# Expert tiles added straight into the residual, and a reordered attention end, in an eight-phase transformer kernel

## The edit

In the order of time:

1. x0's end: the next table's load goes behind the last copy of xnT; the three fillers there go (they stay in x1). In x1, unit 7's exponential goes between the two copies of unit 6, and `sum_values(6, 0)` ahead of `turn_powers(7, 0)`.
2. In x1 the subtraction of units 0 and 7 goes from POOL to DVE.
3. Tree: x1's scores(0) are issued ahead of the tree's last but one product, the table load ahead of the squares of ctx.
4. The turn of the ctx rows goes to the end of the expert layer, the projections to k and v to the start of the slot stage, where nine fillers take the place of 26. ScalarE copies all three.
5. Expert layer: four up-projection banks for the first pair, 3 fillers in place of 15, the second pair's weights turned ahead of its shared product, ScalarE's and TensorE's orders rewritten.
6. Gated: nine pieces of experts in place of eight half-sequences; DVE adds four experts of each sequence, times their gates, straight into x (16 instructions), ScalarE scales the other four (16), POOL adds these (9), TensorE adds 5 tiles in place of 16. The best two are found by max8 and max_index. Pair 0's statistics lie between the takes of the last sequence.
7. x3: the masks are prepared by DVE during the slots, the scale goes into the copy of xnT, masking and minimum work in PSUM, the weights stay undivided, and the division goes into the add. 37 fillers in place of 60.
8. Mix: the shift's factors are multiplied into the weights by POOL at the slots' end, key and receptance are two accumulated matmuls each, receptance and value come out with tokens on the partitions, so that nothing is turned back. 29 fillers in place of 42.

The diff, cut to its core:

```diff
+            if i in (0, self.UNITS - 1):
+                dve.wait_ge(buf.largest_ready, self.unit(i) + 1)
+                dve.wait_ge(buf.below_ready, self.unit(i))
+                nc.vector.tensor_tensor(out=below, in0=below, in1=bc(largest, 3, KEYS),
+                                        op=ALU.subtract).then_inc(buf.below_ready, 1)
...
-        chip.keep_clock(pe, 3, self.SCORES)
-        turn_powers(7, 0)
-        sum_values(6, 0)
+        if self.follows:
+            chip.keep_clock(pe, 3, self.SCORES)
+            sum_values(6, 0)
+            turn_powers(7, 0)
+        else:
+            turn_powers(7, 0)
+            sum_values(6, 0)
...
+            elif i == self.UNITS - 2 and self.follows:
+                exps(self.UNITS - 1)
             take_powers(i, 1)
             if i == 7:
                 chip.take_turned(act, self.p + 1, 0, BESIDE)
+                if self.next_table:
+                    chip.load_table(self.next_table)
...
-            if i == self.UNITS - 3:
+            if i == self.UNITS - 3 and not self.follows:
                 exps(self.UNITS - 1)
-                if self.next_table:
-                    chip.load_table(self.next_table)
...
-            for i in range(1, self.UNITS):
+            for i in range(1, self.UNITS - 1):
                 self.subtract(pool, i)
...
             count(step)
+            if step == self.CHUNKS // 2 - 1:
+                pe.wait_ge(self.act_ready, self.CHUNKS)
+                self.after.scores(pe, 0)
             if step:
                 product(step - 1)
...
-        pe.wait_ge(self.act_ready, self.CHUNKS)
-        self.after.scores(pe, 0)
         product(self.CHUNKS // 2 - 1)
         self.after.scores(pe, 1)
         chip.turn_back(pe, self.back, 1, BESIDE)
...
+        chip.load_table(self.next_table)
         self.after.aside.square(act)
         take_out(1)
-        chip.load_table(self.next_table)
...
+    def up_bank(self, m):
+        return self.UP + m % (self.AHEAD if m < self.C else 2)
...
+            last_user = max((n for n in range(m) if self.up_bank(n) == self.up_bank(m)), default=-1)
+            if last_user >= 0:
+                pe.wait_ge(self.relu_ready, last_user + 1)
...
+        chip.keep_clock(pe, 3, self.PARTS)
+        chip.turn(pe, self.p, 1, BESIDE)
         product(0, 0)
-        chip.keep_clock(pe, 4, self.SPREAD)
-        chip.turn(pe, self.p, 1, BESIDE)
-        chip.keep_clock(pe, 4, self.SPREAD)
         self.route(pe, 1)
         up(1, 0)
         up(1, 1)
-        chip.keep_clock(pe, 3, self.SPREAD)
         turn_parts(0)
         up(1, 2)
...
         up(1, 8)
+        turn_parts(1)
         product(1, 0)
-        turn_parts(1)
         spread_weights(1, 0)
         spread_weights(1, 1)
...
+        self.after.context.turn_unit(pe)
         chip.turn_back(pe, self.back, 1, self.BACK[1])
...
         self.after.take_turned(act, 0)
-        take_out(1)
+        self.after.context.take_unit(act)
+        self.after.context.take_k(act)
+        self.after.context.take_v(act)
...
-        chip.keep_clock(pe, chip.BETWEEN, 4)
+        chip.keep_clock(pe, 3, 5)
+        ctx.make_k(pe)
+        chip.keep_clock(pe, 4, 5)
+        ctx.make_v(pe)
+        chip.keep_clock(pe, 2, 5)
         chip.turn(pe, self.p, 1, TURN[1])
         pe.wait_ge(ctx.folded, 3)
         pe.wait_ge(ctx.consts, 2)
+        pe.wait_ge(ctx.v_ready, 1)
         chip.keep_clock(pe, 10, 5)
...
+    PIECES = [(0, 4, 4), (0, 0, 4), (1, 4, 4), (1, 0, 4), (2, 4, 4), (2, 0, 4),
+              (3, 4, 4), (3, 0, 2), (3, 2, 2)]
...
+        def add_up(j, first, last):
+            if j == 3:
+                pe.wait_ge(chip.updated, nth(self.p, 0))
+            for e in range(first, last):
+                if j == 3:
+                    pe.wait_ge(self.by_scalar, self.HALF * j + e - self.HALF + 1)
+                else:
+                    pe.wait_ge(self.halved, 3 * j + 3)
+                done = nc.tensor.matmul(self.sum_of(j), chip.ident[:, :], self.mixed[:, j, e - self.HALF, :],
+                                        start=False, stop=(e == last - 1))
+            done.then_inc(self.mixed_up, 1)
...
         w.wait(pe)
...
+        route(0)
+        chip.turn(pe, self.p, 1, TURN[1])
+        products(0)
+        route(1)
+        for at in range(1, 4):
+            products(at)
         turn_gates()
-        products(self.Y_BANKS)
+        products(4)
+        products(5)
         for j in range(SEQS):
-            add_up(j)
+            biases(j)
+        for at in (6, 7, 8):
+            products(at)
+        add_up(2, self.HALF, self.HALF + 1)
+        add_up(3, self.HALF, GATED)
...
+        def take(j, e):
+            dve.wait_ge(self.y_ready, self.y_made(j, e))
+            if e:
+                dve.wait_ge(self.by_vector, self.vector_done(j, e - 1))
+            nc.vector.scalar_tensor_tensor(
+                out=chip.x[:, j, :], in0=self.place(j, e), scalar=self.gate[:, j, e:e + 1],
+                in1=chip.x[:, j, :], op0=ALU.mult, op1=ALU.add).then_inc(self.by_vector, 1)
...
+        x = chip.x[:, seqs(0), :]
+        dve.wait_ge(self.halved, 3 * PAIR)
+        dve.wait_ge(self.by_vector, self.vector_done(1, 3))
+        nc.vector.tensor_tensor(out=x, in0=x, in1=self.mixed[:, seqs(0), 0, :], op=ALU.add)            .then_inc(self.merged, 1)
+        dve.wait_ge(self.merged, 1)
+        dve.wait_ge(self.mixed_up, 1)
...
+        for j in range(SEQS - 1):
+            for a in (0, 2):
+                pool.wait_ge(self.by_scalar, self.HALF * j + a + 2)
+                self.chip.nc.gpsimd.tensor_tensor(
+                    out=self.mixed[:, j, a, :], in0=self.mixed[:, j, a, :],
+                    in1=self.mixed[:, j, a + 1, :], op=ALU.add).then_inc(self.halved, 1)
+            pool.wait_ge(self.halved, 3 * j + 2)
...
-        chip.keep_clock(pe, chip.BETWEEN, 4)
+        chip.keep_clock(pe, 18, 4)
+        chip.turn(pe, self.p, 0, TURN[0])
+        chip.keep_clock(pe, 3, 4)
+        chip.turn(pe, self.p, 1, TURN[1])
...
+        def test(g):
             dve.wait_ge(self.powers_ready, nth(0, g))
...
+            total = self.total[:, seqs(g)]
+            nc.vector.tensor_tensor(out=self.valid[:, seqs(g)], in0=total, in1=total,
+                                    op=ALU.is_equal).then_inc(self.tested, 1)
+            nc.vector.reciprocal(self.quotient[:, seqs(g)], total).then_inc(self.inverted, 1)
...
+        def add(g):
+            dve.wait_ge(self.inverse_ready, nth(0, g))
+            dve.wait_ge(self.summed, nth(0, g))
+            for a, j in enumerate(range(SEQS)[seqs(g)]):
+                last = nc.vector.scalar_tensor_tensor(
+                    out=chip.x[:, j, :], in0=bank[:, self.OUT + g, seq(a)],
+                    scalar=self.inverse[:, j:j + 1], in1=chip.x[:, j, :], op0=ALU.mult, op1=ALU.add)
+            last.then_inc(chip.updated, 1)
...
         def key(g):
-            pe.wait_ge(self.mixed_ready, 2 * g + 1)
-            nc.tensor.matmul(bank[:, self.K + g, cols(0)], w["w_k"], flat(0, g), start=True,
-                             stop=True).then_inc(self.k_made, 1)
+            pe.wait_ge(self.padded_ready, nth(0, g))
+            out = by_seq(bank[:, self.K + g, cols(0)])
+            nc.tensor.matmul(out, self.weights[:, self.KEY_NOW, :], self.padded[:, seqs(g), 1:],
+                             start=True, stop=False)
+            nc.tensor.matmul(out, self.weights[:, self.KEY_BEFORE, :],
+                             self.padded[:, seqs(g), 0:TOK], start=False, stop=True)\
+                .then_inc(self.k_made, 1)
...
-        for g in PAIRS:
-            chip.turn(pe, self.p, g, TURN[g])
+        chip.turn(pe, self.p, 0, TURN[0])
         w.wait(pe)
-        for g in PAIRS:
-            chip.keep_clock(pe, 8, self.V)
-            key(g)
...
+        pe.wait_ge(self.prepared, 3)
+        chip.keep_clock(pe, 3, 3)
+        chip.turn(pe, self.p, 1, TURN[1])
+        key(0)
+        key(1)
+        receptance(0)
+        value(0)
+        receptance(1)
+        value(1)
```

499 lines of the change are left out of this document (257 added, 242 removed).

## What the kernel has to compute

```python
x = x + cross_attention(layernorm(x), ctx, 16 heads)                 # x0
x = x + tree_ffn(layernorm(x))           # 8 parallel binary trees of depth 7, silu
x = x + cross_attention(layernorm(x), ctx, 16 heads, clipped scores) # x1
x = x + moe(layernorm(x))                # 16 experts, 4 of them by 2 of 4 groups, and a shared one
x = x + slot_attention(layernorm(x), ctx)# 3 iterations of attention and a GRU cell
x = x + gated_ffn(layernorm(x))          # 8 experts, the best 2 by softmax
x = x + attention(layernorm(x), ctx)     # x3, one head, additive mask, a NaN weight becomes 0
x = x + mix_ffn(layernorm(x))            # token shift
```

```python
k_proj = rmsnorm(ctx) @ Wk.T; v_proj = rmsnorm(ctx) @ Wv.T            # slots, once
...
logits = x @ gate_w.T + gate_b; keep = top 2 of 8                     # gated
out = sum_e softmax(logits kept)[e] * (x @ expert_w[e] + expert_b[e])
...
logits = where(mask < -1, mask, q @ k.T / sqrt(128)); attn = softmax(logits)   # x3
...
xr = mu_r * x + (1 - mu_r) * x_prev; xk = mu_k * x + (1 - mu_k) * x_prev        # mix
out = sigmoid(xr @ W_r.T) * (square(relu(xk @ W_k.T)) @ W_v.T)
```

## The kernel as it stood

| | us |
|---|---|
| runs | 230.82, 233.57, 233.76 |
| median | 233.57 |
| the profiled execution's own time | 233.57 |
| its span, slowest core (7) | 231.8 |
| TensorE busy | 214.1 (92%), 36.1 of it fillers |
| DVE busy | 148.2 (64%) |
| ScalarE busy | 109.6 (47%) |
| POOL busy | 47.6 (21%) |

### Profiler output for the unedited kernel

How to read it: one execution, slowest core, us unless ns; L and a number is a source line. 1 busy time by engine, 2 the same in 40 slices (tenths; PEclk the granted TensorE clock), 3 DMA queues, 4 the chain that set the end, 5 groups by cost and what they waited for, 6 DMA issues and landing times.

```text
span 231.8 us, 3757 instructions; the slowest of 8 cores (224.6 to 231.8 us)
## 1 busy us (share of the span) xinstructions
PE 214.1 (92%) x1277; PEld 168.9 (73%) x1277; DVE 148.2 (64%) x502; ACT 109.6 (47%) x290; POOL 47.6 (21%) x77
## 2 busy tenths in 40 slices
PE   8869997999999969997989988999999989999994
PEld 5548887978878757887756846978787764788872
DVE  5497586177688688956476664356677667255662
ACT  2557758334445567556454631556665513403122
POOL 5291401010010255343010011203021121720110
PEclk9999999589999999999999999999999999888888
DMA  6999300000000000000000000000000000000001
GB/s 123 274 324 334 106 3 3 0 0 0 3 0 1 0 0 4 0 4 0 0 1 3 0 0 0 3 0 0 1 4 0 0 3 0 0 0 4 0 0 45
DMA packets 3067, 7.21 MB, mean 31 GB/s; under 512 B 283, under 2 KB 2075, under 8 KB 2664
## 3 DMA queue, kind: packets, MB, share of 16 engines
q1 hardware_dynamic: 3048, 6.97, 10.0%
HBM read 6.71 MB, written 0.26 MB: 30 GB/s over the span
## 4 chain that ended last, share of the span: by engine, by line
PE 70%; DVE 15%; ACT 7%; issue 5%; POOL 2%; POOLq 0%; DVEq 0%; ACTq 0%
PE bank L229 8%; PE bank L775 8%; PE bank L643 6%; PE bank L998 6%; PE bank L1017 5%; PE bank L761 4%; PE bank L1375 4%; PE bank L2064 3%; PE bank L1346 3%; ACT slots_powers L1837 2%; PE bank L2079 2%; PE bank L275 2%; PE bank L1705 1%; DVE xn L266 1%; PE bank L1008 1%
## 5 line engine op out<-in xcount | busy, mean ns | idle before, releaser
L229 PE MATMUL bank<-idle 128*128 128x256 bf16 x255 | 36.1, 301 | 1.0 <-POOL rms_eps L373 1.0
L229 PEld LDWEIGHTS bank<-idle 128*128 128x128 bf16 x255 | 27.2, 108 | 7.4 <-POOL rms_eps L373 1.0
L258 POOL TENSOR_TENSOR ln_rstd<-ln_shifted_var,minus_half 128x2 f32<-128x2 f32 x16 | 11.2, 702 | 97.7 <-DVE ln_shifted_var L252 97.7
L775 PEld LDWEIGHTS bank<-x_v,head_powersT 128*128 128x128 f32 x192 | 25.4, 200 | 0.6
L775 PE MATMUL bank<-x_v,head_powersT 128*128 128x36 f32 x192 | 25.7, 276 | 0.0
L843 ACT COPY head_powersT<-bank 128x384 f32<-128x384 f32 x32 | 15.2, 481 | 14.0 <-PE bank L761 13.9
L1068 ACT ACTIVATE wide<-bank,w_tree_in 128x256 f32<-128x256 f32 (+1 forms) x32 | 13.5, 471 | 15.9 <-DVE tree_decide L1102 15.9
L761 PE MATMUL bank<-w_first,head_powers 128*128 128x128 f32 x96 | 16.0, 279 | 5.2 <-ACT head_powersT L843 2.6
L643 PE MATMUL bank<-x_own_kT,head_qT 128*128 128x308 f32 x64 | 19.5, 426 | 0.7 <-ACT head_qT L713 0.5
L998 PE MATMUL bank<-xnT,w_tree_in 128*128 128x256 f32 (+1 forms) x64 | 18.9, 416 | 0.3 <-ACT wide L1068 0.3
L761 PEld LDWEIGHTS bank<-w_first,head_powers 128*128 128x128 f32 x96 | 11.9, 151 | 8.4 <-issue 3.6
(11 more groups left out here) (250 smaller groups left out, 412.1 us busy)
## 6 DMA issues: line engine op xcount, KB each, us to landing
w_moe<-in_moe SPq DMA_DIRECT2D x1, 1184.0 KB, 16.6
w_tree_in<-in_tree_in SPq DMA_DIRECT2D x1, 1029.0 KB, 9.7
w_tree_out<-in_tree_out SPq DMA_DIRECT2D x1, 1024.0 KB, 12.7
w_gated<-in_gated SPq DMA_DIRECT2D x1, 584.0 KB, 17.4
w_slots<-in_slots SPq DMA_DIRECT2D x1, 580.0 KB, 13.9
w_masks<-in_masks SPq DMA_DIRECT2D x1, 335.8 KB, 10.1
w_x<-in_x SPq DMA_DIRECT2D x1, 323.5 KB, 6.6
x_stream<-in_x SPq DMA_DIRECT2D x2, 128.0 KB, 4.3
```

What stands on the lines that cost most here:

```text
L229: self.nc.tensor.matmul(self.bank[:, bank, cols(0)], self.idle[:, :], self.idle[:, 0:1].broadcast_to([128, PAIR * TOK]), start=True, stop= ...
L775: last = nc.tensor.matmul(bank[:, self.SUMS, self.WIDTH * part:self.WIDTH * (part + 1)], buf.powersT[:, part, c * TOK:(c + 1) * TOK], self ...
```

## Forecast, written ahead of the run

No single wait bounds it, but waits that one engine hands to the next. Gains summing to 13.1 us off the 231.8 span give 218.7, and 1.8 around it makes 220.5 us, range 217.0 to 227.0.

## Timing with the edit

The changed kernel takes 217.97 us (median of four runs, 217.56 to 218.36) against 233.64 for the kernel before (four runs, 230.82 to 233.76). The profiled execution took 217.56 us with a span of 215.7.

The account below looks back on a forecast made before the run.

Parts of the forecast that it names:

- the 0.81: Granted clock of some cores behind 198 us, costing 3.8 us; forecast to return but cost 1.8, so 2.0 gained.
- rival (b): The 0.81 does not return, since the last stages ask less of TensorE: 218.7 us, chance 0.15.
- x0's end, 0.9: End of heads attention x0: moving the Silu table load removes most of TensorE's 1.36 us wait, gaining 0.9 us.
- The half clock at 41 us, 2.9: Behind x0's end: without TensorE's wait no fall to half clock is expected, gaining 2.9 us, given 0.7.
- rival (c): A half clock stays, at x0's end or anew in the gated stage: 223.4 us, chance 0.22.
- Tree's end, 0 for scores(0): Moving scores(0) starts unit 0's exponentials earlier, scores(1) and the tree's turn back later by about as much: 0.
- x1, 1.3: Heads attention x1: projections leaving 0.5, unit 7's subtraction on DVE 0.42, sum_values(6,0) filling a wait 0.4; sum 1.3 us.
- Expert layer, 3.0: Pair 0's weights spread 2.1 us earlier through four banks and fewer fillers, pair 1's turn 0.9 earlier; sum 3.0 us.
- Gated, 2.0: Gated stage: DVE's takes straight into x cut gate to pair 1's new x from 9.7 to 7.7 us, gaining 2.0.
- x3, 1.0: Context attention x3: some four passes at 0.3 leave the path, the division in the add costs 0.2; gain 1.0 us.
- Mix, 0: Mix stage: DVE's scalings, mixings and the turn back go, TensorE gets 2.2 us more; taken as 0, bounds 1.0 either way.
- Contention of POOL and DVE: Gated stage: takes with one PSUM input are free, the merge with two SBUF inputs could end up to 0.45 us later.

## Review

### Why the prediction came out as it did

The direction and the place of the gains were right; the sum was short by 2.5 us in the median (3.0 in the span: 16.1 in place of 13.1), made of errors of both signs. Work on the cores with a clean clock gave 225.1 - 214.2 = 10.9 where its terms add up to 8.2; the clock gave 5.2 where its terms add up to 4.9. That the clock's part came out so near is luck: a new fall took 1.5 of the 2.9 back, and the 0.81 gave 3.8 in place of 2.0 for a reason that the change may have no part in. The time lies nearer to rival (b)'s 218.7 than to the forecast.

- **x0's end, 0.9: right.** Measured 0.85; TensorE's wait is 0.33 in place of 1.36, and the take of the sums stands behind the load as foreseen.
- **The half clock at 41 us, 2.9: gone, but not for nothing.** The fall moved to 84 us on some cores, and costs 1.5 there. This is rival (c), with another place (x1) and half its price. The forecast took the clock for a property of that one wait. The runs show it fall on some cores, in x0's end, x1 or x1's end (41, 84, 106 to 111 us), and where one place was cured another core or place had it: x1's end with x0's end alone, 108 us with the fillers at 84. The price of 2.9 was read from core 3, which had a fall of its own at 12 to 16 us; by the anchors of core 7 it is 2.69, and the 0.81 cost 3.44, not 3.8.
- **Tree's end, 0 for scores(0): wrong, -0.86.** "Later by about as much" overlooked what queues behind it on TensorE: a wait of 0.90 for q, then 1.90 of products. With scores(0) back 0.55 returns, and with unit 0's subtraction off DVE, where it then stands ahead of the tree's last sum, another 0.32.
- **x1, 1.3: too small, but offset by the tree.** The projections are worth 0.84 where I took 0.5. At pair 0's sum 0.7 of it is hidden by unit 7's subtraction, now ahead of the sum on DVE; the price of the move to DVE (0.42 saved) had left out what stands behind it there. Pair 1 gained 2.28 more, of which 0.63 are the expert layer's, as the run with its old order shows. So x1 gave 2.41 - 0.63 = 1.78, and 1.78 - 0.84 = 0.94 is left for its end, where 0.8 was counted; the subtraction and the new orders there were not tried one by one. With the tree's -0.86 it comes to 0.9 in place of 1.3.
- **Expert layer, 3.0: close, 3.3, by luck in its steps.** 0.63 come ahead of pair 1's sum, 2.17 behind it, and 0.50 from ScalarE's last two copies, which the sum did not have. Pair 0's weights are spread 117.82 - 116.13 = 1.7 behind the routing, not the 0.7 counted, as up-projections still stand between: 1.1 saved in place of 2.1. Pair 1's routing ends 125.09 - 111.20 = 13.9 behind its sum, where it took 15.0 (core 7: 131.76 - 116.75); the last saving, 2.39 to 126.43 - 125.09 = 1.34, is the one forecast (0.9).
- **Projections ahead of the slots, 0: right**, 0.1 late.
- **Gated, 2.0: too small, 2.9.** Eight takes in 2.16 are 0.27 each, four that wait for one another 1.71, the last four 0.33 to 0.35. 6.8 from the gate to x, not 7.7: the last four takes and pair 0's statistics between them take 1.86 (191.88 to 193.74), where 1.2 + 1.9 was counted.
- **x3, 1.0: too small, 2.3 to 2.5**, the largest miss of the work. "Four passes at 0.3" took one instruction for each; the trace has two for each step (0.69, 0.53, 0.54 = 1.76 for the pairs). Scores that start earlier and sums that no longer wait for both pairs make the rest, as far as the rows can be split.
- **Mix, 0: too small, 0.6 to 0.7.** Inside its bounds.
- **The 0.81: rival (b) in its outcome; its reason is not shown.** It did not return, but the kernel before seems not to have it either on three other chips. The changed kernel's four runs on the first chip show none (lowest mean clock 0.989); whether the change did that or chance stays open.
- **Contention of POOL and DVE.** The prediction allowed 0.45 for the merge beside POOL's adds. It took 0.41, as the add behind it that has one input in PSUM (0.42); POOL's pair beside it took 1.13 us where another took 0.95, its longest add 0.72 where the others took 0.45. The Trainium skill (GPSIMD Engine Reference, Specifications) says that POOL shares its SBUF access with VectorE and contends with DVE instructions that have two SBUF inputs. The trace agrees for the merge, which has two.

```profile
189.09 0.95 POOL L2262 TENSOR_TENSOR wide<-wide 128x128 f32<-128x128 f32 x2
...
190.53 1.13 POOL L2262 TENSOR_TENSOR wide<-wide 128x128 f32<-128x128 f32 x2
```

POOL pays here, off the path. At x1's start it is DVE whose time is longer: a pair of L266 takes 1.49 beside POOL's subtraction still, and 0.60 at the slots' start.

The four kernels with one part put back agree with the table by their anchors: 2.92 gated (17.70 - 14.78), 2.26 x3, 0.74 mix, 2.80 expert layer without ScalarE's last copies. Their times stand 2.7, 1.9, 0.65 and 2.5 above the 218.0 of the changed kernel.

### What to carry to other kernels

Follow an instruction that is moved earlier by what queues behind it on its own engine: scores(0) and two subtractions each did what they were moved for, and each held up the statistics behind it. Price a step by the count of its instructions in the trace, not by its formula. After a wait ahead of a fall of the clock is taken away, look on every core for the next place; a few fillers there can pay though they lengthen every core (here 217.49 to 216.25), since the slowest core ends the kernel. Put the copy that the chain waits for ahead of one that is wanted later: the layer's end became 0.50 shorter with that swap on ScalarE.

### What the runs showed of the hardware

The fall to half clock picks other cores in other runs of nearly the same program (cores 5 and 7, 5 alone, 5 and 6, or 2 and 3 at 84 us; 2, 7, or 0 and 4 at 106 to 111). At x1's end it can come out of unbroken work: with scores(0) back for the second time, core 7's TensorE shows no wait from 98 us to the fall, and ran matmuls of 128, 36 and 16 columns ahead of it; the granted clock is 0.79 in 106 to 108 us and 0.50 in 108 to 110. With x0's end alone a wait of 1.20 us stands ahead of it instead (core 5, at 104.42).

A fourth place is off the account above, since the anchors start behind it: in every profile one to five cores fall between 12 and 16 us, behind a wait of TensorE (1.72 us on core 6 after, whose scores L643 then took 2.26 us where core 0's, behind the same wait, took 1.20). Their first sum comes late by less: 35.85 on core 6, 35.58 on core 0.

The 0.81 lay on cores 2, 3, 6 and 7 on the first chip, two of each die, with the other two at full speed beside them. The Trainium skill (TensorE: Matmul & The Clock Gate, Seeing it yourself) tells of a whole die; here it was half of each, and on three other chips no mean clock points to it.
